# Second attention: the causal mask copied into the score bank by ScalarE instead of multiplied in by TensorE

### What does this kernel compute?

```python
q = apply_rope(rmsnorm(q, q_norm_w).transpose(0, 2, 1, 3), cos, sin)
k = apply_rope(rmsnorm(k, k_norm_w).transpose(0, 2, 1, 3), cos, sin)
k, v = jnp.repeat(k, n_rep, axis=1), jnp.repeat(v, n_rep, axis=1)
scores = jnp.einsum('bhqd,bhkd->bhqk', q, k) * scale
scores = jnp.where(causal[None, None], scores, jnp.finfo(scores.dtype).min)
attn = jnp.einsum('bhqk,bhkd->bhqd', jax.nn.softmax(scores, axis=-1), v)
hidden = hidden + attn.transpose(0, 2, 1, 3).reshape(B, S, H * hd) @ o_w.T
```

### What was edited?

ScalarE, behind the four exponentials of a unit, waits until they are done and copies the bf16 mask tile from SBUF into bank 3. TensorE leaves out the product of identity and mask, but for the first unit of all, waits for that copy and adds the score products to what lies in the bank.

```diff
+        g_mk = sem("g_mk")
...
                                                     accum_out=rsum[:, (s.u - 3) % 2, j:j + 1])
                     last.then_inc(g_ex, 1)
+                    if s.live(2):
+
+                        act.wait_ge(g_ex, n - 2)
+                        nc.scalar.activation(bank[3][:], mask[:], ACT.Copy).then_inc(g_mk, 1)
                 if new_seq:
                     act.wait_ge(g_kb, s.seq + 1)
...
                     pe.wait_ge(g_kt, s.g * GB + (s.u - 2) // HKV + 1)
-                    if s.had(3):
-                        pe.wait_ge(g_ex, n - 2)
-
-                    pe.matmul(bank[3][:], ident_b[:], mask[:], start=True, stop=False, skip_group_check=True)
+                    if s.first and s.u == 2:
+                        pe.matmul(bank[3][:], ident_b[:], mask[:], start=True, stop=False, skip_group_check=True)
+                    else:
+                        pe.wait_ge(g_mk, n - 2)
                     for j in range(REP):
                         js = slice(j * T, (j + 1) * T)
                         last = pe.matmul(bank[3][:, js], q_t[:, s.u % 2, js], k_t[:, slot, kv * T:(kv + 1) * T],
```

### Where does the old version spend its time?

How to read it: one execution, slowest core, us unless ns; L and a number is a source line. 1 busy time by engine, 2 the same in 40 slices (tenths; PEclk the granted TensorE clock), 3 DMA queues, 4 the chain that set the end, 5 groups by cost and what they waited for, 6 DMA issues and landing times.

```text
span 1282.1 us, 23711 instructions
## 1 busy us (share of the span) xinstructions
PE 1163.6 (91%) x7770; PEld 1046.4 (82%) x7802; DVE 780.3 (61%) x1620; ACT 654.8 (51%) x1861; POOL 500.7 (39%) x579
## 2 busy tenths in 40 slices
PE   6999999999999999899978999989998998438994
PEld 5888999989998999878867888878987887337983
DVE  3666554335433543476758888887888887525555
ACT  3444444444444444555546676656666665415552
POOL 3111221121112211243356756656655665540345
PEclk9999999999999999999989999999999999869997
DMA  9100000000000020220010500000000002133455
GB/s 338 47 1 2 17 2 18 1 3 1 17 1 3 1 83 1 96 103 17 16 66 1 189 1 2 1 1 0 0 0 0 0 0 81 61 117 98 158 177 174
DMA packets 40859, 60.71 MB, mean 47 GB/s; under 512 B 4555, under 2 KB 35019, under 8 KB 39787
## 3 DMA queue, kind: packets, MB, share of 16 engines
q1 hardware_dynamic: 37699, 51.13, 12.0%
q0 software_dynamic: 3072, 8.39, 2.1%
HBM read 41.12 MB, written 18.38 MB: 46 GB/s over the span
## 4 chain that ended last, share of the span: by engine, by line
PE 66%; DVE 7%; POOL 6%; issue 6%; ACT 4%; DMA 2%; DVEq 0%; POOLq 0%; ACTq 0%; SPq 0%
PE bank L1620 12%; PE bank L1657 9%; PE bank L1808 8%; PE bank L1688 6%; PE bank L1871 5%; PE bank L1648 4%; PE bank L1630 4%; PE bank L1961 3%; PE bank L2001 3%; PE bank L1896 2%; POOL token_scratch L644 2%; PE bank L1749 2%; PE bank L1638 2%; PE bank L2032 2%; PE bank L1928 1%
## 5 line engine op out<-in xcount | busy, mean ns | idle before, releaser
L541 POOL TENSOR_TENSOR p<-p,rinv 128x512 f32<-128x512 f32 x64 | 66.5, 1040 | 416.3 <-DVE rinv L1211 416.2
L857 ACT ACTIVATE p<-bank,nb,rq 128x128 f32<-128x128 f32 x256 | 113.7, 454 | 130.5 <-DVE nb L1422 130.4
L726 ACT ACTIVATE p<-bank,nmax 128x128 f32<-128x128 f32 x256 | 90.4, 365 | 119.5 <-DVE nmax L1199 119.5
L601 POOL TENSOR_TENSOR qr<-qr,rb 128x512 f32<-128x512 f32 x64 | 81.8, 1278 | 103.5 <-DVE rb L1385 103.1
L1620 PE MATMUL bank<-cur_hi,wqk_hi 128*128 128x512 f32 x256 | 110.3, 431 | 4.2 <-DVE cur_lo L1152 4.2
L1207 DVE COPY pt<-bank 128x512 f32<-128x512 f32 x64 | 44.2, 690 | 109.6 <-PE bank L1638 106.8
L1620 PE MATMUL bank<-cur_hi,wqk_lo 128*128 128x512 f32 x256 | 102.9, 402 | 0.0
L1620 PE MATMUL bank<-cur_lo,wqk_hi 128*128 128x512 f32 x256 | 102.7, 401 | 0.0
L735 ACT ACTIVATE o_hi<-bank,bqkv 128x512 fp32r<-128x512 f32 x64 | 44.1, 689 | 100.1 <-PE bank L1648 100.1
L1871 PE MATMUL bank<-wo_hi,o_hi 128*128 128x256 f32 x256 | 74.8, 292 | 7.9 <-DVE o_lo L1461 7.7
L1215 DVE SCALAR_TENSOR_TENSOR o_lo<-bank,bqkv,o_hi 128x512 fp32r<-128x512 f32 x64 | 48.0, 751 | 51.5 <-ACT o_hi L735 51.5
(11 more groups left out here) (247 smaller groups left out, 3852.2 us busy)
## 6 DMA issues: line engine op xcount, KB each, us to landing
xs<-token_scratch SPq DMA_DIRECT2D x46, 128.0 KB, 2.4
expert_scratch<-eo SPq DMA_DIRECT2D x46, 128.0 KB
wqk_raw<-in_wqk SPq DMA_DIRECT2D x8, 512.0 KB, 9.7
gate<-gates_scratch SPq DMA_DIRECT2D x8, 512.0 KB, 3.8
token_scratch<-zeros SPq DMA_DIRECT2D x1, 3968.0 KB, 13.3
w_raw<-in_w SPq DMA_DIRECT2D x2, 1408.0 KB, 6.2
xres<-in_x SPq DMA_DIRECT2D x4, 512.0 KB, 9.5
wv_raw<-in_wv SPq DMA_DIRECT2D x8, 256.0 KB, 9.8
```

Of the source, the lines that this page charges most:

```text
L541: nc.gpsimd.tensor_tensor(p1[:, h % 2], p1[:, h % 2], rinv[:, h % 2].unsqueeze(2).broadcast_to([P, GB, T]), ALU.mult).then_inc(a_pn, 1)
L601: nc.gpsimd.tensor_tensor(qr[:, s.u % 2], qr[:, s.u % 2], rb[:], ALU.add).then_inc(g_qr, 1)
L726: last = nc.scalar.activation(p1[:, h % 2, b], bank[3][:, b * T:(b + 1) * T], ACT.Exp, bias=nmax[:, h % 2, b:b + 1], accum_out=rsum[:, h % ...
L857: last = nc.scalar.activation(p2[:, (s.u - 3) % 2, j], bank[3][:, j * T:(j + 1) * T], ACT.Exp, scale=rq[:, (s.u - 3) % 4, j:j + 1], bias=n ...
```

### What were the times without the change?

| quantity | value |
|---|---|
| median of three runs | 1282.87 us |
| the profiled execution, its own time | 1283.95 us |
| span of its trace | 1282.1 us |
| busy: TensorE, VectorE, ScalarE, GpSimd | 1163.6, 780.3, 654.8, 500.7 us |
| granted TensorE clock, mean | 0.97 of full speed |
| second attention in the trace | about 666 to 1100 us |
| pieces of a plain step on TensorE in the chain: query product, output product, weighted values, turned queries, turned probabilities, mask, scores | 1.40, 1.43, 0.70, 0.44, 0.44, 0.22, 0.89 us |

### What did the forecast say?

TensorE paced at about 25.2 us per four-step sequence; the closed path through ScalarE, VectorE and TensorE, 24.3 plus 1.75, would take over at 26.0. 0.8 us over 16 sequences: 13, partly hidden, so 9; 1292 us, 8 in 10 between 1278 and 1304.

### What happened to the run time?

Change in run time: +1.6%.

The change made the kernel slower: 1303.4 us (median of eight) against 1283.2 us for the kernel before in the same comparison, a ratio of 1.0158 (95% interval 1.0141 to 1.0175), or some 20 us.

The account below looks back on a forecast made before the run.

Parts of the forecast that it names:

- The loop's growth in a plain step: Second attention, ScalarE-VectorE loop: copy and wait put about 0.65 us before the square, from 5.44 to about 6.1 us.
- The plain sequences: Second attention, four-step sequences: closed path through ScalarE, VectorE and TensorE becomes 26.0 us, 0.8 us more per sequence.
- The step that failed: Second attention: 0.8 us over 16 sequences gives 13 us, partly hidden by VectorE's longest norm and routing work, so 9.
- growth of 1.75: Closed path of a four-step sequence: gains 2 x 0.65 + 0.44 = 1.75 us, from some 24.3 to 26.0.
- 0.9 us of slack behind TensorE: Four-step sequence before the change: TensorE has about 25.2 us of work, the closed path takes some 24.3 us.
- The 14 us to be won: TensorE, second attention: removing the mask's product saves 63 x 0.22 = 14 us if nothing else moved.
- strongest way to the other side: Second attention: VectorE and ScalarE's lead hides the copies, TensorE stays the limit, about 1272 us; faster by over 0.2%: 0.15.
- The hand-over to TensorE: TensorE's scores, second attention: wait for exponentials plus copy, 0.65 us, instead of exponentials plus 0.22 us of product.

### Why the prediction had the direction right and the size wrong

The forecast was 1292 us, 9 us slower; measured were 1303.4 us, some 20 us slower, at the upper end of the forecast's range of 1278 to 1304.

The main cause of the slower time: ScalarE's copy and the wait before it stand between the exponentials and the square, inside a closed loop of ScalarE and VectorE (bias, exponentials, square, evictions, low part, maximum, next bias), and this loop had next to no slack. It grew from 5.44 to 6.10 us in a plain step, and 35 of the 63 steps grew by 0.55 to 0.72 us. The number that shows it: with the same copy at the same place, but into a spare tile that nobody reads, and with the mask's product kept on TensorE, the kernel was already slower by a ratio of 1.0119 (15 us of the change's 20). With those copies moved to ScalarE's idle time at the end of the step the ratio was 1.0011, within the noise.

- **The loop's growth in a plain step** was forecast as 0.65 us, to about 6.1 us. It measured 0.66, to 6.10. The forecast had read from one row that the square started before the exponentials had drained, and so put the wait on top of the copy.
- **The plain sequences** (four steps without routing work) were forecast at 0.8 us more each. The six nearest to them, from the bias of step 1 to that of step 5 and from there to step 9 in each of the last three groups, took 25.26 to 25.31 us before and 0.93 to 1.07 us more after, 6.0 us in all; the forecast's share was 4.8.
- **The step that failed** is what the forecast made of the other sequences: it gave them the same 0.8 us, then took 4 us off for steps in which long norm and routing work on VectorE would hide part of the copy, and so came from 13 us to 9. Outside the six plain sequences the stage grew by 20.96 - 6.0 = 15.0 us, where the forecast left 9 - 4.8 = 4.2. The 0.8 us was what remained of a growth of 1.75 after 0.9 us of slack behind TensorE. Many of the steps outside the plain sequences had no such slack, since TensorE didn't pace them: over the first 14 distances of the stage, removing the mask's product changed 0.06 us and doubling it 0.6 us, and the change added 7.3. VectorE's extra work stands in series in the loop there, and the copy adds nearly its full length: 6.75 became 7.41 us in a step with norm transposes, 9.82 became 10.49 in one with routing. The copy was hidden in nine of the 63 steps, three of them with norm statistics (6.58 and 6.59 us); in all nine ScalarE had sat 0.64 to 1.02 us before the square anyhow, until VectorE had read the query bank. The long step with keys and values gave back 0.26 us (8.08 and 7.82), since it had waited for TensorE.
- **The 14 us to be won** were put aside by the forecast as not to be had; that holds, and more strongly than it was argued. With the product removed and nothing in its place the kernel was only 5 us faster (ratio 0.9962), and this is the nearest that was run to a copy that costs nothing. The forecast's strongest way to the other side, 1272 us, lay beyond that. It had counted 0.9 us of slack behind TensorE in every plain sequence; with the product removed, 0.88 us of TensorE's work, three of the six gave back only 0.21 to 0.24 us (25.07 us left), so another limit stood close behind. By the Trainium skill, "Perfetto Trace Analysis", section "Identifying the Most-Contended Engine", the busy share of matmuls is no good measure of how close TensorE is to its roofline, because pipelined instructions look smaller in the trace. Here the share misled in another way, as a measure of what less work would win: TensorE was busy 49.84 of 50 us, with the product removed still 49.16, and 0.22 us less work per step did not shorten a plain step at all (5.44 and 5.45 us).
- **The hand-over to TensorE** was in the sum, as exponentials plus 0.65 us instead of plus 0.22. It is real but small: with the copy kept idle and the product away, the ratio was 1.0134 against the change's 1.0158, some 3 us with overlapping intervals. TensorE's wait for the copy is the most striking new line of the profile (36.7 us in 36 waits over the whole stage, against 13.7 us in 14 waits for the exponentials before), and it is largely the effect of the loop: with the idle copy, no product and no hand-over TensorE waited 23.5 us in 27 waits for the exponentials.
- **TensorE's clock** was not in the sum, and it does not explain the outcome: one step took 1.5 us longer before, and another 1.7 us longer after, in stretches at half the clock.

What stays open: the share of the hand-over is known only to within a few us. Each distance was read in one trace of each kernel, so how often a step falls into a stretch at half clock is not known.

### What carries over to other kernels?

Before work moves from a full engine to one with idle time, ask where in that engine's order it is put: inside a closed loop the copy cost nearly its full length in most turns, and in the gap in which the engine waits for its next input it cost nothing to be measured. Read the loop's length from the distance between two starts of the same instruction, and compare it with the pieces of the engine that seems full; where the two are level, less work on one brings little (5 of 14 us here) and more work on either costs at once. TensorE at 49.84 of 50 us busy did not say that a second loop of the same length ran beside it. Extra work of a partner hides a delay only when it runs beside it, not when both stand in series in the same loop.

### What did the runs show of the hardware?

- A wait on ScalarE for its own previous instructions is not free: alone, with the square behind it, it made a plain step 0.29 us longer (5.44 to 5.73 us) and the kernel some 6 us slower. Without the wait the square started before the last accumulator read had ended.
- The copy of the bf16 mask took 0.602 us into PSUM as fp32, and 0.630 us into SBUF as bf16 at the same place of the step. The Trainium skill, "ScalarE: Activation LUTs", section "Step-by-step: what each stage is for", says that ScalarE writes to PSUM faster than to SBUF. These two agree with it, though the element type of the result differs as well.
- Moved to the end of the step, the same SBUF copy took a median of 0.662 us.
- TensorE's granted clock fell to half for some 3.5 us after short idle times, in the middle of a busy stage. In the kernel before, TensorE stood idle 2.26 us while the next group's input was being made; products of the same shape then started 0.43 us apart instead of 0.23, and the step took 8.89 us instead of the 7.33 to 7.36 at full clock. The same step of the next group had an idle time of 2.25 us before it and kept the full clock (7.36 us). So one trace differs from another by 1.5 us at a place that no edit touched: over all kernels these two steps took 7.33 to 7.36 us or 8.73 to 8.90.
